# Two transformer layers with routed experts: layer 1's weights loaded at another place, expert choices made from the logits, gamma and beta on VectorE, shared FFN pieces placed anew

**Profiler page.** The page is one execution under the profiler, slowest core; times in us unless marked ns, Lnnn a source line. Parts: engine busy times, 40 slices in busy tenths (PEclk is TensorE's granted clock), DMA queues, the critical chain, the costliest instruction groups (busy, mean ns, idle before and its releaser), DMA issues.

```text
span 450.4 us, 7814 instructions
## 1 busy us (share of the span) xinstructions
PE 398.4 (88%) x2552; PEld 324.7 (72%) x2553; DVE 212.9 (47%) x567; ACT 140.7 (31%) x350; POOL 127.4 (28%) x153
## 2 busy tenths in 40 slices
PE   8899999968789999999999997599997359999990
PEld 7687888857645767766677654567886349999990
DVE  2877888845755444444544341346654501221211
ACT  1133211124201433344334434234542114234320
POOL 0345556540020100011001000666511067221131
PEclk9999999986979999999999999879999559999996
DMA  7997780008120100001000001333897015854000
GB/s 246 368 418 312 277 313 10 11 19 346 83 86 12 33 30 23 23 29 33 20 23 21 23 12 31 111 97 94 319 395 292 31 46 185 289 206 189 15 15 15
DMA packets 17685, 57.43 MB, mean 128 GB/s; under 512 B 3856, under 2 KB 9827, under 8 KB 14586
## 3 DMA queue, kind: packets, MB, share of 16 engines
q1 hardware_dynamic: 12062, 48.45, 29.1%
q0 software_dynamic: 3584, 5.59, 4.4%
q10 hardware_dynamic: 2012, 3.04, 2.0%
HBM read 52.30 MB, written 6.60 MB: 131 GB/s over the span
## 4 chain that ended last, share of the span: by engine, by line
PE 77%; DVE 8%; DMA 4%; issue 4%; ACT 3%; POOL 2%; DVEq 0%; POOLq 0%; SPq 0%; ACTq 0%
PE psum L1346 15%; PE psum L1512 8%; PE psum L1523 7%; PE psum L1359 5%; PE psum L1348 5%; PE psum L1358 5%; PE psum L1174 4%; PE psum L1211 4%; PE psum L1162 3%; PE psum L1234 3%; PE psum L1290 2%; PE psum L1369 2%; PE psum L1460 2%; DMA wres<-results_by_slot,slots 2%; PE psum L1261 2%
## 5 line engine op out<-in xcount | busy, mean ns | idle before, releaser
L1346 PE MATMUL psum<-wres,xgT 128*64 x192 | 85.7, 596 | 2.4 <-DVE xgT L1009 2.0
L1348 PE MATMUL psum<-wt,xgT 128*64 128x512 f32 x192 | 85.7, 596 | 0.0
L538 POOL DMA_INDIRECT xg<-rows_of_layer,index x16 | 16.3, 1016 | 126.9 <-PE psum L1162 108.9
L1346 PEld LDWEIGHTS psum<-wres,xgT 128*64 128x64 f32 x192 | 25.0, 137 | 34.6 <-issue 33.4
L1358 PE MATMUL psum<-wres,hT 128*64 x192 | 44.1, 379 | 2.2 <-ACT hT L599 2.2
L791 DVE TENSOR_TENSOR h_sb<-h_sb,psum 128x256 f32<-128x256 f32 x48 | 20.2, 422 | 52.5 <-ACT h_sb L699 52.5
L1359 PE MATMUL psum<-wt,hT 128*64 128x256 f32 x192 | 44.1, 379 | 0.0
L781 ACT ACTIVATE wres<-psum,b 128x150 f32<-128x150 f32 x64 | 24.8, 387 | 58.1 <-PE psum L1512 51.7
L1512 PE MATMUL psum<-wres 128*128 128x150 f32 x256 | 36.2, 301 | 0.8 <-DVE wres L1121 0.8
L699 ACT ACTIVATE h_sb<-psum 128x256 f32<-128x256 f32 x48 | 18.4, 384 | 58.7 <-PE psum L1348 58.7
L1014 DVE COPY wt<-wres 128x512 f32 x96 | 36.2, 421 | 0.7 <-issue 0.7
(11 more groups left out here) (193 smaller groups left out, 714.3 us busy)
## 6 DMA issues: line engine op xcount, KB each, us to landing
wres<-in_experts SPq DMA_DIRECT2D x8, 2304.0 KB, 11.7
wres<-in_w SPq DMA_DIRECT2D x16, 1024.0 KB, 7.6
wres<-in_ctx SPq DMA_DIRECT2D x10, 361.0 KB, 3.5
results_by_slot<-y_sb SPq DMA_DIRECT2D x16, 128.0 KB, 1.7
wres<-in_ctx ACTq DMA_DIRECT2D x5, 361.0 KB, 11.3
rows_of_layer<-wres SPq DMA_DIRECT2D x8, 200.0 KB
rows_of_layer<-rows_sb SPq DMA_DIRECT2D x8, 100.0 KB
out<-wres SPq DMA_DIRECT2D x8, 100.0 KB
```

The lines of the kernel that those rows point to most:

```text
L1346: mm(bank(j, rows=ROWS0), xgT[:, k * P:k * P + ROWS0], gu_part(off, k, j), start=k == 0, stop=k == KC - 1)
L1348: last = mm(bank(j)[ROWS0:P], xgT[:, k * P + ROWS0:(k + 1) * P], wt[j * KC + k][:, :], start=k == 0, stop=k == KC - 1)
```

**Timings so far.**

| what | before |
| --- | --- |
| time, median of three runs | 451.75 us |
| time of the profiled execution | 452.3 us |
| its span | 450.4 us |
| mean granted TensorE clock, share of full speed | 0.938 |
| TensorE matmul busy | 398.4 us (88%) |
| VectorE / ScalarE / GpSimd busy | 212.9 / 140.7 / 127.4 us |
| moved by DMA | 57.43 MB, mean 128 GB/s |

**Computes.**

```python
x = x + xattn0(layernorm(x), ctx)       # 16 heads, softmax over each head's 16 channels, linear attention
x = x + ffn0(layernorm(x))              # layernorm with gamma and beta inside; router over 8 experts
#   probs = softmax(logits); top_v, top_i = top_k(probs, 2); gates = softmax(top_v)
#   out = sum over the two chosen experts of gate * swiglu_768(normed) + swiglu_256(normed)   (the shared FFN)
x = x + xattn1(layernorm(x), ctx, ctx)  # one head: softmax(q k^T / 16) v, one W and b for q, k and v
x = x + ffn1(layernorm(x))              # router over 8 experts, one choice, capacity 150 rows each
#   y = (gelu(buf @ w1 + b1) @ w2 + b2) * chosen probability   (hidden width 1024)
```

**Modification.**

- Layer 1's first four experts' weights are no longer issued right after the last keys of the second attention, but after all eight batches have their expert results added (`x2_ready` is 8), in SyncE's queue behind the stores of rows 0 to 4 and ahead of those of rows 5 to 7.
- The largest and second largest expert of a token are found on the logits, not on the probabilities. The exponentials of layer 0 move behind the expert steps, where the gates are made; those of layer 1 behind the sums by batch.
- Gamma and beta are applied by VectorE (two operations of three operands, one of them the normalisation), not by GpSimd (two operations of its own).
- The shared FFN's pieces stand otherwise: piece 3 up moves behind the last logits, the ranking's products between pieces 4 and 5, all pieces down behind the last one up; the pieces down use six PSUM banks, and their last four sums stand behind the copy of the first tile's rows.
- In layer 1's experts the two halves of a result are released for their scatter one by one.

```diff
 LOGITS1 = (3, C)
-SHARED_BANKS = (3, 5, 0, 1)
+SHARED_BANKS = (3, 5, 0, 1, 4, 7, 3, 5)
 WB = 4
...
-            for e in range(WB):
-                load_layer1(e)
             for n in range(NB):
+                if n == NB - 3:
+                    after(sp, s.x2_ready, NB)
+                    for e in range(WB):
+                        load_layer1(e)
                 after(sp, s.x3_ready, n + 1)
...
                     tt(q_bv, q_sb, rows4[0:TOK, 0:C], ALU.add).then_inc(s.q_plus_bv, 1)
-                if d is not None:
-                    after(pool, s.n2_ready, d + 1)
-                    tt(n2, n2, rows4[0:TOK, 2 * C:3 * C], ALU.mult).then_inc(s.scaled_by_gamma, 1)
-                    after(pool, s.xn_transposed, d + 1)
-                    pool.wait_ge(s.scaled_by_gamma, d + 1)
-                    tt(row(rows_sb, d), n2, rows4[0:TOK, 3 * C:4 * C], ALU.add).then_inc(s.nrm_ready, 1)
                 if a is not None:
...
             for e in range(NE):
-                pool.wait_ge(s.y1_ready, e + 1)
                 for m in range(2):
+                    pool.wait_ge(s.y1_ready, 2 * e + m + 1)
                     nc.gpsimd.indirect_dma_start(
...
                         gate(i)
-                if t == NB + 1:
-                    load_table(ACT.Exp)
+                if t == NB + 2:
+                    gate(2)
...
-            act.wait_ge(s.centred, 1)
-            nc.scalar.activation(be["exp"][:, :], be["cent"][:, :], ACT.Exp).then_inc(s.exponentials, 1)
-            for i in range(2, PIECES):
+            for i in range(3, PIECES):
                 gate(i)
...
             run_tiles(act, tile)
+            act.wait_ge(s.centred, 1)
+            nc.scalar.activation(be["exp"][:, :], be["cent"][:, :], ACT.Exp).then_inc(s.exponentials, 1)
+            act.wait_ge(s.gap, 1)
+            nc.scalar.activation(tb["second"][:, :], tb["gap"][:, :], ACT.Exp).then_inc(s.gap_exp, 1)
             result(beat(0, STEPS - 1))
-            act.wait_ge(s.gap, 1)
-            nc.scalar.activation(tb["egap"][:, :], tb["gap"][:, :], ACT.Exp).then_inc(s.gap_exp, 1)
+            act.wait_ge(s.gap, 2)
+            nc.scalar.activation(tb["egap"][:, :], tb["pgap"][:, :], ACT.Exp).then_inc(s.gap_exp, 1)
...
                 after(dve, s.sh_down_done, n + 1)
-                tt(row(x_sb, n), bank(SHARED_BANKS[n % 4], C, TOK), row(x_sb, n), ALU.add).then_inc(s.x1s_ready, 1)
+                tt(row(x_sb, n), bank(SHARED_BANKS[n], C, TOK), row(x_sb, n), ALU.add).then_inc(s.x1s_ready, 1)
...
                 if d is not None:
-                    after(dve, s.nrm_ready, d)
-                    normalise(1, d, n2, row(x_sb, d), s.rstd1).then_inc(s.n2_ready, 1)
+                    if d == 0:
+                        after(dve, s.rows_in, 64)
+                    nc.vector.scalar_tensor_tensor(n2, row(x_sb, d), mv[1][:, 0:1], rows4[0:TOK, 2 * C:3 * C],
+                                                   ALU.subtract, ALU.mult).then_inc(s.n2_ready, 1)
+                    after(dve, s.rstd1, d + 1)
+                    after(dve, s.xn_transposed, d + 1)
+                    dve.wait_ge(s.n2_ready, d + 1)
+                    nc.vector.scalar_tensor_tensor(row(rows_sb, d), n2, rstd[1][:, :], rows4[0:TOK, 3 * C:4 * C],
+                                                   ALU.mult, ALU.add).then_inc(s.nrm_ready, 1)
                 if a is not None:
...
                     moments(1, c, row(x_sb, c), s.moments1, (1.0 + EPS, EPS * EPS))
-                if t == NB + 1:
-                    for i in range(2):
-                        shared_hidden(i)
...
             after(dve, s.consts2_in, 16)
+            for i in range(2):
+                shared_hidden(i)
...
-            def probabilities(layer, at):
-                after(dve, s.logits_done, NB * (layer + 1))
-                logits = split(bank(at[0], NB * NE, TOK, at=at[1]), NB)
-                then(reduce(tb["max"][:, :], logits, ALU.max))
-                tt(by_token("cent"), logits, each(tb["max"][:, :], NE), ALU.subtract).then_inc(s.centred, 1)
+            expert_m = split(const("expert_m", TOK), NB)
+            def first_largest(src, top, hot):
+                then(reduce(tb[top][:, :], src, ALU.max))
+                then(tt(by_token("eq"), src, each(tb[top][:, :], NE), ALU.is_equal))
+                then(tt(by_token("eqm"), by_token("eq"), expert_m, ALU.mult))
+                then(reduce(tb["idx"][:, :], by_token("eqm"), ALU.min))
+                then(tt(hot, expert_m, each(tb["idx"][:, :], NE), ALU.is_equal))
+            def by_batch(ap):
+                return split(ap, NB)
+            def below_top(logits):
+                tt(by_token("cent"), by_batch(logits), each(tb["max"][:, :], NE), ALU.subtract).then_inc(s.centred, 1)
+            def share_of_top(layer):
                 after(dve, s.exponentials, layer + 1)
...
                 then(nc.vector.reciprocal(tb["rec"][:, :], tb["sum"][:, :]))
-                then(tt(by_token("probs"), by_token("exp"), each(tb["rec"][:, :], NE), ALU.mult))
-            expert_m = split(const("expert_m", TOK), NB)
-            def first_largest(src, top, hot):
-                then(reduce(tb[top][:, :], by_token(src), ALU.max))
-                then(tt(by_token("eq"), by_token(src), each(tb[top][:, :], NE), ALU.is_equal))
-                then(tt(by_token("eqm"), by_token("eq"), expert_m, ALU.mult))
-                then(reduce(tb["idx"][:, :], by_token("eqm"), ALU.min))
-                then(tt(by_token(hot), expert_m, each(tb["idx"][:, :], NE), ALU.is_equal))
...
-            probabilities(0, LOGITS0)
-            first_largest("probs", "top1", "hot1")
-            then(nc.vector.scalar_tensor_tensor(be["masked"][:, :], be["hot1"][:, :], -4.0, be["probs"][:, :], ALU.mult, ALU.add))
-            first_largest("masked", "top2", "hot2")
+            logits0 = bank(LOGITS0[0], NB * NE, TOK, at=LOGITS0[1])
+            after(dve, s.logits_done, NB)
+            first_largest(by_batch(logits0), "max", by_token("hot1"))
+            then(nc.vector.scalar_tensor_tensor(be["masked"][:, :], be["hot1"][:, :], NEVER, logits0, ALU.mult, ALU.add))
+            first_largest(by_token("masked"), "top2", by_token("hot2"))
             then(tt(hots[:, 0:NB * NE], be["hot1"][:, :], be["hot2"][:, :], ALU.add))
...
-            tt(tb["gap"][:, :], tb["top2"][:, :], tb["top1"][:, :], ALU.subtract).then_inc(s.gap, 1)
-            for i in range(2, 6):
-                shared_hidden(i)
+            below_top(logits0)
+            tt(tb["gap"][:, :], tb["top2"][:, :], tb["max"][:, :], ALU.subtract).then_inc(s.gap, 1)
+            shared_hidden(2)
...
             nc.vector.scalar_tensor_tensor(slots0[:, :], tilen, float(ROWS0), place, ALU.mult, ALU.add).then_inc(s.slots_ready, 1)
-            for i in range(6, PIECES):
+            for i in range(3, PIECES):
                 shared_hidden(i)
...
             nc.vector.tensor_scalar(index0[:, :], bank(7, STEPS), float(NT), None, ALU.add).then_inc(s.index_ready, 1)
-            for n in range(6):
+            for n in range(NB // 2):
                 shared_sum(n)
...
                 upper_gate_up(first, j)
-            for n in range(6, NB):
+            next_rows(beat(0, 0))
+            for n in range(NB // 2, NB):
                 shared_sum(n)
-            next_rows(beat(0, 0))
             after(dve, s.rows_in, 64)
...
+            share_of_top(0)
             after(dve, s.gap_exp, 1)
+            nc.vector.scalar_tensor_tensor(tb["pgap"][:, :], tb["second"][:, :], -1.0, tb["rec"][:, :], ALU.add, ALU.mult).then_inc(s.gap, 1)
+            after(dve, s.gap_exp, 2)
             then(nc.vector.tensor_scalar(tb["gden"][:, :], tb["egap"][:, :], 1.0, None, ALU.add))
...
-            probabilities(1, LOGITS1)
-            first_largest("probs", "top1", "hot1")
-            then(nc.vector.tensor_copy(hots[:, 0:NB * NE], be["hot1"][:, :]))
+            logits1 = bank(LOGITS1[0], NB * NE, TOK, at=LOGITS1[1])
+            hot1 = hots[:, 0:NB * NE]
+            after(dve, s.logits_done, 2 * NB)
+            first_largest(by_batch(logits1), "max", by_batch(hot1))
             sum_batches().then_inc(s.hots_ready, 1)
+            below_top(logits1)
+            share_of_top(1)
...
                     last.then_inc(s.proj_done, 1)
-                if t == NB + 1:
-                    shared_up(2)
-                    shared_up(3)
                 if t != NB:
...
                     transpose_rows(4, row(rows_sb, d)).then_inc(s.nrm_transposed, 1)
+                if t == NB + 1:
+                    shared_up(2)
...
             def shared_down(n):
-                after(pe, s.sh_hid, min(KC * (n // 2 + 1) + (2 if n in (2, 3) else 0), PIECES))
-                after(pe, s.x1s_ready, n - 3)
+                after(pe, s.sh_hid, KC if n < 2 else PIECES)
+                if n == 5:
+                    after(pe, s.index_ready, 1)
+                after(pe, s.x1s_ready, n - 5)
                 for k in range(KC):
```

(46 more changed lines are left out.)

**Effect.** Slower: a run takes 1.0% more time than it did.

Over 17 runs each the changed kernel takes 455.11 us (median, 453.74 to 458.22) and the kernel before 451.83 us (447.78 to 453.7): ratio 1.010, 95% interval 1.0071 to 1.0129. The profiled execution after took 453.74 us, the fastest of its 17; its span is only 1.4 us longer than the one shown of before, so the two traces show less than half of the 3.3 us between the medians. The mean granted TensorE clock was 0.950 in it and 0.938 in the traced execution of the kernel before, so a part of each difference in time between the two traces can be the clock's. Times in the text are medians of all runs, while ratios and their intervals leave out runs that were slow as a whole, so the two can differ by some tenths of a per cent.

A forecast was written before the change was run, and what follows sets the result against it. The prediction took TensorE to bound the first attention's beats and the expert steps, with gains where the chain leaves it: 5.5 (gather) + 1.7 (layer 1's routing) + 2.5 (layer 0's) = 9.7 us, so about 442 us, range 437 to 449.

The forecast's parts named there:

- The gather: Second attention: the chain's 8.47 us wait for one gather shrinks once the weights load behind the last gather; about 5.5 us less.
- The late row stores: Rival: last three batches' stores, queued behind 8 MB of weights, hold layer 1's gathers about 8 us; no separate chance given.
- The other half of that rival: Layer 0's routing: TensorE's waits give its 2.5 us back; with the late stores, near 453 us; no separate chance given.
- Layer 1's routing: Layer 1: operations from the maximum's subtraction to its second search, a copy and a repeated maximum leave the chain; about 1.7 us.
- Gamma and beta on VectorE: First attention's beats and expert steps: adds under half a microsecond a beat to VectorE, an engine with gaps; costs nothing.
- Layer 0's routing: Layer 0: VectorE's weight copies run beside the last pieces down, so the first expert product starts about 2.5 us earlier.

**Why the prediction was wrong.**

The prediction was 442 us, 9.7 us less than before; the change made it 3.3 us more (455.11 against 451.83, ratio 1.010). The main cause is layer 1's 8 MB of weights: loaded behind the last gathers, they fill the DMA engines until 358 us, just when the last normalised rows of layer 1 have to be stored and read back, and the first gather of layer 1 starts 3.0 us later behind its indices. With the weights alone back at their old place the kernel took 450.9 us, ratio 1.0006 to the kernel before: 4.2 us, the largest of three costs, though the intervals do not part it from the next. The two others are the order of VectorE's products for the shared FFN (3.2 us by the medians, 1.9 by the ratios), and VectorE's two operations on gamma and beta (3.3 us at the end of the first attention, not sharply measured at the end of the kernel). With all three undone the kernel took 445.2 us, ratio 0.9889: even then the gain is 5.0 of the 9.7 us by that ratio.

- **The gather, forecast 5.5 us less, gave nothing that the traces show.** The prediction took the 8.47 us that one gather held the chain, less a median gather, as what its removal would bring. The gathers did become quick (3.7 us), but TensorE had the work of earlier batches in the meantime (busy in 9.8 of the 10 us from 320 to 330); the stretch from the last expert result to layer 1's indices shrank by 0.8 us once the routing's own gain is taken off, and it shrank as much with the weights put back alone (78.8 us against 78.7). In the four kernels run with the weights put back it took 78.0 to 79.4 us, in the four traced with the late weights 78.7 to 79.2 us. This is the term that failed most: a row of the chain says who released last, not by how much the next one would have been earlier.
- **The late row stores were named as the strongest way to the other side, and given too small a chance.** The prediction laid them to the queue that they share with the weights and priced them at 8 us. They came: the last store took 13.2 us to land, of which 3.0 us were not hidden behind the routing. The shared queue is little of the reason: with the stores on ScalarE's queue and the weights where the change has them, the store still took 11.85 us and the kernel 455.2 us. The other half of that rival came too: the first expert product, which it had no sooner than before, was 2.1 us later in the trace.
- **Layer 1's routing, forecast 1.7 us less by finding the largest on the logits, gave 1.7** from the last transposes to the indices (11.7 to 10.0 us). It was then lost whole, since the gather no longer waited for the indices but for the store.
- **Gamma and beta on VectorE were to cost nothing, as under half a microsecond a beat on "an engine with gaps".** The two operations took 0.48 and 0.64 us in place of 0.41, so 0.7 us. The gap, 1.65 us of a beat, lay where GpSimd's subtraction (1.91 us) and ScalarE's exponentials (1.06 us) stand between VectorE's maximum and its sum, and the sum began 0.13 us after the exponentials. The two operations stood outside the gap and lengthened each beat from 9.86 to 10.64 us: 3.3 us by the last one. That TensorE was busy all the time in these beats hid that a second chain was just as long. What of the 3.3 us reaches the end isn't settled: with the two operations given back to GpSimd alone the kernel was 2.2 us quicker by the medians and 0.3 by the ratios, and with them as the only one of the three costs left it was 1.3 and 2.6 us slower than without.
- **Layer 0's routing, forecast 2.5 us earlier at the first expert product, did shrink by 2.3 us,** counted from the end of the last projection (32.9 to 30.6 us); but the projection ended 4.4 us later, and since the clock was granted lower before in most of this stretch (0.66 against 1.00 from 106 to 114 us), how much of the 2.3 us is the change's is not shown. The prediction saw that TensorE's last piece of the shared FFN's first product would wait for VectorE's ranking and took that wait as given. It was 4.8 us long and needless: the product that it waited for had its inputs long before, and with two products moved ahead of the ranking the first expert product came at 127.5 and not at 132.7 us and the kernel took 452.0 us.

**What to carry to other kernels.**

Before a long wait on the chain is priced, look for what else was due just behind it: the gain ends where the next releaser stands, and here a wait of 8.5 us was worth under 1 us. A transfer moved out of one wait should be laid over what follows at its measured rate: 8 MB at about 400 GB/s are 20 us of full DMA engines, and the small stores issued in the last of those 20 us landed behind them, on either of the two queues tried. And an engine's idle share is room for more work only where the idle time lies: work put elsewhere in a closed round lengthens the round, and here even the idle stretch was not free (2.00 us for an operation of 0.48).

**What the runs showed of the hardware that was not expected.**

A VectorE operation can be held for the whole length of a GpSimd operation. VectorE's product of x and gamma (two inputs from SBUF) takes 0.48 us; in the kernel that had it moved into VectorE's idle stretch, begun 0.2 us after GpSimd's subtraction of 1.91 us, it took 2.00 us in all five beats with the subtraction and 0.48 us in the next, without. The second operation took 0.48 us alone and 0.64 us in the changed kernel, beside a GpSimd sum of 0.81 us. An operation with one SBUF input, VectorE's statistics of a batch, took its usual 0.43 us inside the same subtraction in the changed kernel. The Trainium skill's page "SBUF — State Buffer", section "Who interferes with whom", says that a VectorE instruction with two SBUF inputs contends with a GpSimd instruction that reads SBUF and that the later one blocks; the trace agrees, 2.00 against 0.48 us.

The last small store beside a large load landed 5 us after the load's full rate ended at 358 us: 11.85 us after its issue on a queue of its own and 13.2 us behind the load on the same one. The Trainium skill's page "DMA: Bandwidth & Descriptors", section "Queues, rings and completion order", says that each DMA engine takes turns between the queues that have work for it; the trace agrees so far as both queues moved data from 346 to 358 us, 4.63 MB on SyncE's and 0.38 MB on ScalarE's. The stores on ScalarE's queue had 8.6% of the engines' time there, and a queue of their own brought the last of them 1.4 us.

TensorE's granted clock did not follow from the wait just ahead of a stretch. The last products of layer 0's experts stand behind the same wait of 2.2 us for ScalarE's copy in every kernel. Windows over these products (us, then busy us of PE, PEld, DVE, ACT and POOL, the granted clock, the DMA share, GB/s), in the changed kernel

```profile
278.20:281.30 3.10, 2.82 (x25) 1.77 (x25) 0.59 (x3) 1.64 (x4) 0.00 (x0) 1.00 0.02 5
```

and in the one with the two shared products moved ahead of the ranking alone:

```profile
273.10:277.80 4.70, 4.49 (x25) 2.58 (x25) 0.59 (x3) 1.59 (x3) 0.00 (x0) 0.64 0.01 3
```

All five profiled kernels without this move (the one before among them) ran them at 1.00, the full 2.4 GHz; all four with it at 0.64 to 0.67, partly at 1.2 GHz, and lost 1.5 to 1.7 us there. The 135 us ahead of them hold the same operations at full clock in all of them; what tells the two groups apart at that point stays open.
